# Mixing the magnitudes of two channel pairs together: nine rounds on TensorE once a pair instead of six after every body

### Which function is being tuned?

```python
xr = x.reshape(Bb * C, 1, Hh, Ww)
kern = filters.reshape(SO * 2, 1, K, K)
feat = jax.lax.conv_general_dilated(xr, kern, window_strides=(1, 1), padding=[(pad, pad), (pad, pad)], ...)
feat = feat.reshape(Bb, C, SO, 2, Hh, Ww)
mag = jnp.sqrt(feat[:, :, :, 0] ** 2 + feat[:, :, :, 1] ** 2)
mag = jnp.swapaxes(mag, -1, -2).reshape(Bb, C * SO, Hh, Ww)
y = jnp.einsum('oc,bchw->bohw', w1, mag) + b1[None, :, None, None]
...
return (y - mean) / jnp.sqrt(var + 1e-05)
```

### What was edited?

Every channel pair leaves a main tile for each of the two channels (two row phases of 32 magnitudes each per matmul set) and a rest tile with what does not fit in 32 columns. Before, the four row phases of `mix` were served by one body alone: three rounds fill all eight tiles with the main products, and three more have only four tiles in use with the rest. After it, the bodies of a pair share `py` differently: in odd bodies the row phases change roles (a second set of filters, twice the filter slots), the split magnitudes and mixing weights of both bodies are held (`mhl` and `w1x` get a leading index), and `mix` runs once for two bodies: three rounds for the main products of the even one, three for those of the odd one, three for the rests of both. It stands at the end of an even body and mixes the pair before; at the end of an odd body there is no mixing. The unscaled filters lie in `sqr`. VectorE's and ScalarE's waits count mixings of pairs.

```diff
+MIX_MAIN = [[(par, t, 2 * (par ^ rest) + t, rest) for rest in range(2) for t in range(2)] for par in range(2)]
+MIX_REST = [(par, 2, 2 * (1 - par) + t, 2 + t) for par in range(2) for t in range(2)]
...
-        mhl = sb("mhl", [P, 2, TILES0, CHUNK], F16, s0)
+        mhl = sb("mhl", [P, 2, 2, TILES0, CHUNK], F16, s0)
...
-        fws = sb("fws", [P, FSLOTS, C], F32, s0)
-
-        fwx = sb("fwx", [P, 2, WSLOTS, C], F16, s0)
+        fwx = sb("fwx", [P, 2, 2, WSLOTS, C], F16, s0)
...
-        w1x = sb("w1x", [P, 2, UNITS, C], F16, s0)
+        w1x = sb("w1x", [P, 2, 2, UNITS, C], F16, s0)
...
+        fws = sqr[:, :, :].rearrange("p t n -> p (t n)")[:, 0:2 * FSLOTS * C].rearrange("p (a g m) -> p a g m", a=2, m=C)
...
             def group_out(g):
                 act.wait_ge(staged, 1)
-                act.wait_ge(mixed, g * CQ + (CQ + 1))
+                act.wait_ge(mixed, g * (CQ // 2) + (CQ // 2 + 1))
...
-            def advance(t, cp):
-
+            def advance(g, i, par):
+
+                t = g * CQ + i * 2 + par
                 powers(t)
-                ve.wait_ge(mixed, t + 1)
-                for i in range(TILES0):
-                    split(t, i)
-                nc.vector.tensor_copy(w1x[:, :, :, :].rearrange("p h u m -> p (h u m)"),
-                                      w1hl[:, bass.ds(cp, 1), :, :].rearrange("p o h n -> p (o h n)")
+                ve.wait_ge(mixed, g * (CQ // 2) + i + 1)
+                for tile in range(TILES0):
+                    split(t, tile, par)
+                nc.vector.tensor_copy(w1x[:, par, :, :, :].rearrange("p h u m -> p (h u m)"),
+                                      w1hl[:, bass.ds(i * 2 + par, 1), :, :].rearrange("p o h n -> p (o h n)")
                                       ).then_inc(w1x_ready, 1)
...
             def mix():
 
 
-                for part in (((0, 0, 0), (1, 1, 0), (0, 2, 1), (1, 3, 1)), ((2, 2, 2), (2, 3, 3))):
+                for part in (MIX_MAIN[0], MIX_MAIN[1], MIX_REST):
                     for wt, h in PRODUCTS:
                         for half in range(2):
                             rows = slice(64 * half, 64 * half + 64)
-                            for tile, phase, unit in part:
+                            for par, tile, phase, unit in part:
                                 last = nc.tensor.matmul(py[32 * phase:32 * phase + 32, half, :],
-                                                        w1x[rows, wt, unit, :], mhl[rows, h, tile, :],
+                                                        w1x[rows, par, wt, unit, :], mhl[rows, par, h, tile, :],
                                                         start=False, stop=True, skip_group_check=True)
                 last.then_inc(mixed, 1)
...
                 direct_pass(buf, 1)
-                pe.wait_ge(maghl_done, t + 1)
-                pe.wait_ge(w1x_ready, t + 1)
-                if buf == 1:
+                if buf == 0:
+                    pe.wait_ge(maghl_done, t + 1)
+                    pe.wait_ge(w1x_ready, t + 1)
+                    nc.tensor.sem_inc(passed, 1)
+                    mix()
+                else:
                     pe.wait_ge(y_zero, g + 1)
-                nc.tensor.sem_inc(passed, 1)
-                mix()
+                    nc.tensor.sem_inc(passed, 1)
```

More of the change, by code:

```diff
@@ L21 @@
+import itertools
 import math
@@ L374, in _ @@
         def _(sp):
-            sp.dma_start(fws[:, :, :].rearrange("p g m -> p (g m)"), fw).then_inc(fw_in, 16)
+            sp.dma_start(fws.rearrange("p a g m -> p (a g m)"), fw).then_inc(fw_in, 16)
             for h in range(2):
@@ L721, in _ @@
                 root_of(NG * CQ - 1, i)
-            act.wait_ge(mixed, NG * CQ + 1)
+            act.wait_ge(mixed, NG * CQ // 2 + 1)
             nc.scalar.activation(X[:, (NG - 1) * 2 * CHUNK:NG * 2 * CHUNK], py[:, :, :].rearrange("p h n -> p (h n)"),
@@ L814, in _ @@
             link(nc.vector.memset(norm[:, :, W + 1], 0.0))
-            nc.vector.memset(mhl[:, :, :, :].rearrange("p h t n -> p (h t n)").bitcast(F32), 0.0).then_inc(maghl_done, 1)
-            nc.vector.memset(w1x[:, :, :, :].rearrange("p h u m -> p (h u m)").bitcast(F32), 0.0).then_inc(w1x_ready, 1)
+            nc.vector.memset(mhl[:, :, :, :, :].rearrange("p a h t n -> p (a h t n)").bitcast(F32), 0.0).then_inc(maghl_done, 1)
+            nc.vector.memset(w1x[:, :, :, :, :].rearrange("p a h u m -> p (a h u m)").bitcast(F32), 0.0).then_inc(w1x_ready, 1)
             ve.wait_ge(fw_in, 16)
-            nc.vector.tensor_reduce(fmax[:, :], fws[:, 0:4, 0:SO].rearrange("p g s -> p s g"), AX.X, ALU.max, apply_absolute_value=True).then_inc(fmax_ready, 1)
+            nc.vector.tensor_reduce(fmax[:, :], fws[:, 0, 0:4, 0:SO].rearrange("p g s -> p s g"), AX.X, ALU.max, apply_absolute_value=True).then_inc(fmax_ready, 1)
             batch_stats(0, xt0_in)
@@ L855, in _ @@
             for kind, i0, i1 in ((0, 0, 8), (1, 8, FSLOTS)):
-                last = nc.vector.tensor_tensor(fws[:, i0:i1, :], fws[:, i0:i1, :],
-                                               frec32[:, kind, :].unsqueeze(1).broadcast_to([P, i1 - i0, C]), ALU.mult)
+                last = nc.vector.tensor_tensor(
+                    fws[:, :, i0:i1, :], fws[:, :, i0:i1, :],
+                    frec32[:, kind, :].unsqueeze(1).unsqueeze(1).broadcast_to([P, 2, i1 - i0, C]), ALU.mult)
             link(last)
[L859 to L865, removed]
+            nc.vector.tensor_tensor(fws[:, :, 4:8, :], fws[:, :, 4:8, :], fws[:, :, 0:4, :], ALU.add)
+            link(nc.vector.tensor_tensor(fws[:, :, 8:12, :], fws[:, :, 8:12, :], fws[:, :, 12:16, :], ALU.add))
+            link(nc.vector.tensor_tensor(fws[:, :, 8:10, :], fws[:, :, 8:10, :], fws[:, :, 16:18, :], ALU.add))
+            nc.vector.tensor_copy(fwx[:, :, 0, 0:12, :], fws[:, :, 0:12, :])
+            link(nc.vector.tensor_copy(fwx[:, :, 0, 12:14, :], fws[:, :, 18:20, :]))
+            nc.vector.tensor_tensor(fwx[:, :, 1, 0:12, :], fws[:, :, 0:12, :], fwx[:, :, 0, 0:12, :], ALU.subtract)
+            nc.vector.tensor_tensor(fwx[:, :, 1, 12:14, :], fws[:, :, 18:20, :], fwx[:, :, 0, 12:14, :],
                                     ALU.subtract).then_inc(fw_split, 1)
@@ L889, in powers, with split, advance_pairs @@
                     nc.vector.tensor_tensor(sqr[:, i, :], sqr[:, i, :], sqi[:, i, :], ALU.add).then_inc(power_done, 1)
-            def split(t, i):
+            def split(t, i, par):
                 done = t * TILES0 + (i + 1)
                 ve.wait_ge(mag_done, done)
-                nc.vector.tensor_copy(mhl[:, 0, i, :], mag[:, i, :]).then_inc(mag_hi, 1)
+                nc.vector.tensor_copy(mhl[:, par, 0, i, :], mag[:, i, :]).then_inc(mag_hi, 1)
                 ve.wait_ge(mag_hi, done)
-                ins = nc.vector.tensor_tensor(mhl[:, 1, i, :], mag[:, i, :], mhl[:, 0, i, :], ALU.subtract)
+                ins = nc.vector.tensor_tensor(mhl[:, par, 1, i, :], mag[:, i, :], mhl[:, par, 0, i, :], ALU.subtract)
                 if i == TILES0 - 1:
                     ins.then_inc(maghl_done, 1)
-            def advance(t, cp):
+            def advance(g, i, par):
+                t = g * CQ + i * 2 + par
                 powers(t)
-                ve.wait_ge(mixed, t + 1)
-                for i in range(TILES0):
-                    split(t, i)
-                nc.vector.tensor_copy(w1x[:, :, :, :].rearrange("p h u m -> p (h u m)"),
-                                      w1hl[:, bass.ds(cp, 1), :, :].rearrange("p o h n -> p (o h n)")
-                                      ).then_inc(w1x_ready, 1)
+                ve.wait_ge(mixed, g * (CQ // 2) + i + 1)
[3 more added lines that the diff above has]
+                                      w1hl[:, bass.ds(i * 2 + par, 1), :, :].rearrange("p o h n -> p (o h n)")
+                                      ).then_inc(w1x_ready, 1)
+            def advance_pairs(g, i0, i1, after=None):
+                with ve.Fori(i0, i1) as i:
+                    for par in range(2):
+                        advance(g, i, par)
+                        if after is not None:
+                            after(i, par)
             def clear_y(g):
@@ L930, in x_sums @@
                                    X[:, bass.ds(n * CHUNK + NPIX, CHUNK)]).then_inc(x_stat, 1)
-            with ve.Fori(0, CQ) as cp:
-                advance(cp, cp)
+            advance_pairs(0, 0, CQ // 2)
             ve.wait_ge(xt_in, 16 * (B - 1) * NCH)
@@ L938, in _, with two_sums @@
                 with ve.Fori(g0, g1) as g:
-                    advance(g * CQ, g * 0)
+                    advance(g, g * 0, 0)
                     clear_y(g - 1)
                     group_stats(g - 1)
+                    advance(g, g * 0, 1)
                     if run == 1:
[L943 to L946, removed]
+                        def two_sums(i, par):
+                            x_sums(i * 4 + (2 * par - 4))
+                            x_sums(i * 4 + (2 * par - 3))
```

(44 more changed lines are left out.)

### Where does the old version spend its time?

One profiled execution on the slowest core, in us unless ns is written; L12 is line 12 of the kernel. 1 busy time (PEld: TensorE's weight loads), 2 busy tenths in 40 slices (PEclk: granted clock), 3 DMA queues, 4 the chain that ended last, 5 costly groups with the idle time before them and its releaser, 6 DMA issues.

```text
span 2861.3 us, 166304 instructions
## 1 busy us (share of the span) xinstructions
PE 2614.3 (91%) x73582; PEld 1482.1 (52%) x73582; DVE 2010.8 (70%) x3515; ACT 1635.8 (57%) x2903; POOL 272.3 (10%) x134
## 2 busy tenths in 40 slices
PE   2789979898999999899999999996999799998969
PEld 1455545555555555555555655653655355543534
DVE  5567877777676676767677766767666686777874
ACT  1566757676777767577776777774767431220300
POOL 0010031211000020300001000003000031212020
PEclk9999999999999999999999999998999899998979
DMA  5999869797888989788899899985778410000214
GB/s 145 261 280 263 213 188 304 187 254 185 212 210 209 297 245 262 183 211 209 212 247 303 229 251 244 237 211 134 197 186 210 131 74 1 1 1 33 81 33 162
DMA packets 142538, 535.95 MB, mean 187 GB/s; under 512 B 15864, under 2 KB 15896, under 8 KB 140824
## 3 DMA queue, kind: packets, MB, share of 16 engines
q1 hardware_dynamic: 142488, 535.27, 70.4%
HBM read 467.44 MB, written 67.77 MB: 187 GB/s over the span
## 4 chain that ended last, share of the span: by engine, by line
PE 82%; DVE 10%; DMA 4%; issue 2%; ACT 1%; POOL 1%; SPq 0%; DVEq 0%; ACTq 0%
PE pc L1289 22%; PE pc L1274 20%; PE py L1317 11%; PE pc L1384 8%; PE pn L1304 8%; PE pw L1304 3%; PE pc L1467 3%; PE pc L1502 2%; DMA patch<-planes_x 2%; DVE mhl L895 2%; DVE mhl L897 2%; PE pn L1276 1%; PE pw L1276 1%; DVE bst L776 1%; DMA patch<-planes_d 1%
## 5 line engine op out<-in xcount | busy, mean ns | idle before, releaser
L889 DVE TENSOR_TENSOR sqr<-sqr,sqi 128x512 f32<-128x512 f32 x768 | 523.4, 712 | 411.5 <-ACT sqi L671 371.6
L1289 PE MATMUL pc<-patch,fwx 64*32 64x512 f16 x24576 | 791.8, 380 | 21.2 <-issue 9.4
L1274 PE MATMUL pc<-patch,fwx 64*32 64x512 f16 x12288 | 740.1, 382 | 46.0 <-DMA patch<-planes_x 42.4
L897 DVE TENSOR_TENSOR mhl<-mag,mhl 128x512 f16<-128x512 f32 x768 | 575.3, 749 | 26.4
L1274 PEld LDWEIGHTS pc<-patch,fwx 64*32 64x32 f16 x12288 | 385.8, 92 | 345.7 <-issue 128.1
L1289 PEld LDWEIGHTS pc<-patch,fwx 64*32 64x32 f16 x24576 | 395.1, 92 | 315.8 <-issue 43.4
L680 ACT ACTIVATE mag<-sqr 128x512 f32<-128x512 f32 x768 | 484.1, 631 | 78.2 <-DVE sqr L889 77.8
L895 DVE CAST mhl<-mag 128x512 f16<-128x512 f32 x768 | 365.2, 476 | 216.0 <-ACT mag L680 213.7
L1317 PE MATMUL py<-mhl,w1x 64*32 64x512 f16 x9252 | 401.3, 383 | 79.2 <-DVE w1x L907 39.9
L663 ACT ACTIVATE pc<-pc 128x512 f32<-128x512 f32 x512 | 298.0, 582 | 288.5 <-PE pn L1276 239.3
L1304 PE MATMUL pw<-patch,fwx 64*32 64x512 f16 x6144 | 442.1, 382 | 1.5 <-issue 1.5
(11 more groups left out here) (193 smaller groups left out, 2625.2 us busy)
## 6 DMA issues: line engine op xcount, KB each, us to landing
patch<-planes_d SPq DMA_DIRECT2D x512, 545.0 KB, 6.5
patch<-planes_x SPq DMA_DIRECT2D x256, 545.0 KB, 5.9
planes_d<-HL SPq DMA_DIRECT2D x16, 714.0 KB
HL<-basis SPq DMA_DIRECT2D x32, 256.0 KB, 2.6
out<-X SPq DMA_DIRECT2D x32, 256.0 KB, 2.0
X<-xt SPq DMA_DIRECT2D x24, 256.0 KB, 12.1
wload<-ibasis SPq DMA_DIRECT2D x6, 1024.0 KB, 7.6
planes_d<-HL SPq DMA_DIRECT2D x16, 374.0 KB
```

Of the source, the lines that this page charges most:

```text
L889: nc.vector.tensor_tensor(sqr[:, i, :], sqr[:, i, :], sqi[:, i, :], ALU.add).then_inc(power_done, 1)
L897: ins = nc.vector.tensor_tensor(mhl[:, 1, i, :], mag[:, i, :], mhl[:, 0, i, :], ALU.subtract)
L1274: nc.tensor.matmul(quadrant(re_bank[ri], half, img), fwx[rows, wt, 4 + 2 * kt + ri, :], moving, start=first, stop=kt == wt == 1)
L1289: last = nc.tensor.matmul(quadrant(bank, half, img), fwx[64 * t:64 * t + 64, wt, 2 * kt + ri, :], window(buf, img, t, half, h, 4 * kt + (0 ...
```

### How fast was the old version?

| | before |
|---|---|
| time, median of 3 runs | 2860.34 us (2858.93 to 2865.51) |
| the profiled execution: its own time | 2863.45 us |
| the profiled execution: span | 2861.3 us |
| TensorE (PE) busy | 2614.3 us, 91% |
| VectorE (DVE) busy | 2010.8 us, 70% |
| ScalarE (ACT) busy | 1635.8 us, 57% |
| chain that ended last | PE 82%, DVE 10%, DMA 4% |

### Did it help?

The edit cost 2.4% of the run time.

| | before | after |
|---|---|---|
| median of the runs | 2862.56 us (2858.93 to 2865.51) | 2931.6 us (2928.3 to 2935.99) |
| the profiled execution: its own time | 2863.45 us | 2928.3 us |
| span | 2861.3 us | 2926.5 us |
| TensorE busy | 2614.3 us | 2545.4 us |

The changed kernel is slower: ratio 1.0236, 95% interval 1.0219 to 1.0254, which is 69 us by the medians.

What follows compares the result with a forecast made beforehand. It took TensorE to bound the kernel where the change acts; a pair costing 3.24 instead of 2.68 us adds about 72 us over 128 pairs, and doubled filters perhaps some us: 2936 us, range 2912 to 2968 us.

Steps and rivals of the forecast that it cites:

- the mixing covers ScalarE's squares: Between direct pass and next even pass: six mixing rounds just hide ScalarE's squaring up to pn, which ends at 1708.18.
- three rounds a pair as a gain (84 us): Mixing, by rounds alone: 128 x 0.66 = 84 us gained; set aside because the mixing also covers ScalarE's squares.
- The first sentence: Where the change acts: TensorE bounds the kernel, busy 299.5 of 300 us at full clock; VectorE and ScalarE have slack.
- the pause of the odd body: End of odd body, no mixing: TensorE stands still from 1706.99 to shortly after 1708.18, about 1.26 us.
- rival sum: Mixing of each pair, counted by rounds: 2.68 to 1.98 us, 84 us gained, about 2776 us; faster 0.08.
- The doubled filter work: At the kernel's start: the doubled filters, priced by no row, may add some us.
- The transfers: DMA, at a share of 0.96: gets a little more room, so it should add nothing.
- The upper end of the range: Whole kernel: up to 2968 us, leaving room for a lower granted clock from TensorE's new pauses.
- The strongest way to a faster kernel: Odd bodies: ScalarE reaches pn early enough to expose little wait, so rounds count; about 2776 us, faster 0.08.

### Why was the prediction right, and where its size was a little off?

**The main cause.** Between the end of a body's direct pass and the next body's even pass two things run side by side. TensorE mixes; and ScalarE squares the imaginary banks and then the bank `pn`, which the even pass overwrites and so needs free. From the end of the direct pass ScalarE's path takes 1.34 us, with six rounds of mixing beside it, with three or with none. Six rounds (sets of eight matmuls side by side) take 6 x 0.22 = 1.32 us, so in the kernel before they filled time that TensorE would have waited anyway. The change puts nine rounds (1.94 us where six took 1.34) behind the even bodies and none behind the odd ones. The odd bodies saved nothing, since the mixing gave way to a pause of the same length (a wait of 1.13 us for ScalarE, 116 times, 131.0 us in all), and the even bodies grew from 7.94 to 8.59 us. With three of the nine rounds moved back behind the odd body, and all else of the change kept, the kernel took 2859.17 us instead of 2931.6.

**The step that carried it: the mixing covers ScalarE's squares.** The prediction refused to count three rounds a pair as a gain (84 us), and read from two timelines that `pn` was squared only 1.2 us after the direct pass. That held. The kernel before with three rounds a body left out still took 2857.34 us, with 110.0 us of waiting for ScalarE in their place; with the square of `pn` moved up instead it took 2871.69 us; with both, 2801.38 us, against 2865 to 2868 us for the kernel before beside them. Two paths of the same length stood side by side, and only shortening both gave more than 8 us back.

**The first sentence was too simple.** It said that TensorE bounds the kernel where the change acts, busy 299.5 of 300 us, and that ScalarE has slack. The share was true and the conclusion only half: with half of the mixing left out TensorE was busy 282.4 us of the same stretch and the bodies took as long. ScalarE was busy for only 223.7 of the 300 us, and still the next pass began 0.15 us behind the end of its square, as it does where TensorE visibly waits for it.

**The size.** The prediction put a pair at 0.56 us more and all of them at 72 us; in the median a pair cost 0.64 to 0.65 us more. The even body grew by what the prediction had for it, 1.98 - 1.34 = 0.64 us: 0.60 us between the start of the mixing and the next pass, and about 0.05 us in the passes behind it, which start without a pause. The term that was mis-sized is the pause of the odd body, put at 1.26 us from the end of the direct pass and measured at about 1.34: TensorE starts 0.14 us after the end of the square, and the prediction allowed 0.07. Its own rows had the right value, since there too the pass began 0.15 us behind the square and 1.34 us behind the direct pass. (In its rival sum, 2.68 to 1.98 us would be 0.70 us a pair; the 0.66 us that it multiplied is three rounds.)

The bodies' 128 x 0.65 would be 83 us, and the medians show 69. Most bodies keep to the sum: 114 of 128 even bodies grew by 0.6 to 0.7 us. The difference lies where TensorE also waits for something else, above all at the ends of the 16 groups of 16 bodies: from the last square of `pn` in a group to the first of the next, the 15 distances add up to 182.7 us before and 160.9 us after. There TensorE had waited for the mixing weights at the end of an odd body, where the changed kernel no longer mixes; these waits fell from 39.9 us before to 10.3 us after, and with three rounds back behind the odd bodies they were 41.8 us again. Part of this gain was lost in longer distances at the starts of the groups; how much each of these waits is worth was not tested. So a pause that was put too short and a saving at the group ends that was not foreseen ran against each other. The sum, 2860 + 72 = 2932 us, with some 4 us on top that no row priced, came so near to 2931.6 us partly by luck.

**The start, the transfers and the clock.** The doubled filter work put off the first square of `pn`: it starts at 70.5 to 71.8 us in the three profiles with the second set of filters and at 68.5 to 69.9 us in the four without, so it costs about 2 us. The transfers added nothing, as was forecast: TensorE's waits for the first image window of a body add up to 35.1 us after and 42.4 us before. The upper end of the range was left open for a lower granted clock from the new pauses. It did not come: in the steady stretch the clock was 1.00 with a pause of 1.13 us in every second body, as without it. The Trainium skill (Perfetto Trace Analysis, section Matmul Optimizations) says that the matmul engine scales its power with utilization, so that matmuls should run back to back in batches; for pauses of this length no run here shows a lower clock.

**The other side.** The strongest way to a faster kernel was that ScalarE reaches `pn` early enough. With the square of `pn` moved one place up in the changed kernel the odd bodies fell from 7.94 to 7.64 us and the kernel to 2899.2 us: in that direction, but not enough to pay for the longer even bodies.

### What carries over to other kernels?

Work on the busiest engine is worth its time only where no other path of the same length runs beside it: before counting removed matmuls as gained time, look what the next matmul needs and when that comes. A list of waits may not show it: here a busy share of 299.5 of 300 us and no wait for ScalarE in the list hid that the pass began 0.15 us behind ScalarE's square. Work that hides another engine's latency should stay spread over the places where the latency occurs; packed together, as here, it leaves one place bare and lengthens the other. Where two paths tie, shortening either one alone shows next to nothing, and the experiment that shortens both tells a tie from a third limit.

### What did the runs show of the hardware?

ScalarE's activations of 128x512 are listed with 0.59 to 0.60 us, yet the next one on the engine starts 0.48 to 0.50 us after the one before (in the changed kernel three squares in a row start at 1711.62, 1712.12 and 1712.60). For ScalarE's own queue the shorter figure counts, but for another engine that waits for the result it is the whole listed length and a further 0.14 us, as TensorE's next pass shows: it starts at 1713.34 behind the square that ends at 1713.20, and, with the square moved one place up, at 1710.88 behind 1710.74. The Trainium skill (Perfetto Trace Analysis, section Optimizing Scalar/DVE Operations) states that part of the profiled latency overlaps with the next instruction, and the trace agrees.
